# Transposes moved from TensorE to crossbar DMAs, with a deeper pipeline, in a two-layer graph attention kernel

## The chip, the cores and the metric

The kernel runs on one core of one Trainium2 chip. The metric is the device time of one execution in microseconds (us). A core has five engines that run beside one another and meet at semaphores: PE (TensorE, matrix products), DVE (VectorE), ACT (ScalarE), POOL (GpSimd) and SP (SyncE, which here only issues DMAs). The profile calls the weight loads of PE "PEld".

## The reference

There are 64 graphs (B) of 256 nodes (N) with 512 features (D), and an integer adjacency matrix of 256 x 256 for each. Two layers follow each other, and no graph needs another one:

```
h  = relu(layernorm(x))                          # layer 0: one attention over rows
Wh = h @ W;  e = leaky(Wh@a1 [rows] + Wh@a2 [columns])
x  = x + leaky(softmax(where(adj > 0, e, -9e15), axis=1) @ Wh)

h  = relu(layernorm(x))                          # layer 1: 8 heads of 64
q, k, v = h @ Wq + bq, h @ Wk + bk, h @ Wv + bv
p  = softmax(where(adj > 0, q k' / 8, -1e9), axis=-1)
x  = x + relu((p @ v) @ Wo + bo)
```

## The kernel before, in words

**Split numbers.** Every product is made from 16-bit parts. A float32 tile t becomes hi = fp16(t) and lo = fp16(t - hi), and a product a @ b becomes three: a_hi b_hi, a_hi b_lo, a_lo b_hi (`split_product`, lines 350 to 352). So each operand that is made on the chip costs an eviction for hi (on ACT) and one for lo (on DVE).

**Transposes.** The operands h (of both layers), the probabilities p and the attention's output o are needed with their features, or their keys, on the partitions. In the kernel before, PE transposes the float32 tile in blocks of 128 x 128 into the PSUM tile `tr` (`to_transposed` L343, `transpose_probs` L396). `tr` has two banks; ACT casts each bank to hi (L545), DVE subtracts for lo (L688, L691) and frees the bank. One graph has seven such steps: T0 and T1 (h of layer 0 and 1), PT0 to PT3 (two heads each) and OT (o). Each is 8 blocks on PE, 2 evictions on ACT and 2 on DVE.

**Order.** Each engine runs one list of steps, written out by hand in its `body`, unrolled over the iterations. An iteration n works on four graphs: N (load and statistics of graph n+2), A (layer 0 of graph n+1 and the projections of q and k), C (attention of graph n) and W (output of graph n-1). All products except scores and p @ v go through the two banks of `pj` in a fixed order (`PJ_STEPS`). The scores of two heads fill the one tile `lg` (two banks), so `scores(u+1)` waits until DVE has masked `scores(u)`. The steps' names are: WH0, WH1 (h @ W of two row halves), S (the two attention vectors), ZT (layer 0's logits), AT0, AT1 (layer 0's attention times Wh), Q0, Q1, K0, K1 (halves of q and k, features on the partitions), V0, V1, WO0, WO1 (the output's projection).

**Other engines.** DVE masks the scores with a running maximum (L707), takes statistics (L715), writes the normalised h of layer 1 (`hn`, L843), makes the leaky parts (L789, L816) and the result (L831, L836). ACT does the exponentials (L562), the hi parts of the projections, and the normalised h of layer 0 (L554). POOL only adds the residual twice (L320 for `x1`, L327 for `x1_kept`) and makes the norm's factors (L307, L309). SP issues three DMAs per graph: the loads of x and adj, the store of y.

## Time and profile before

| | before |
|---|---|
| runs shown | 3, median 2819.85 us (2819.45 to 2820.94) |
| the profiled execution, its own time | 2819.63 us |
| its span, first to last instruction | 2817.8 us |
| PE / DVE / ACT / POOL busy | 98 % / 76 % / 59 % / 16 % of the span |
| DMA queue of SP | 9.7 % of 16 engines' span, 89.93 MB |
| mean granted TensorE clock | 0.992 of 2.4 GHz |

The span is what the trace covers; 1.8 us of the execution's own time lie around it. Busy time counts instructions with their latency, and matmuls overlap in the pipeline, so 98 % of PE is no peak rate: what a product costs is read from the distance between the starts of two that follow each other. Each graph repeats the same pattern, so one stretch in the middle stands for all.

### The profile page before, as it was taken

The page shows a single profiled execution, that of the slowest core. Times are in us where ns is not written, and L with a number is a line of the kernel's source. Part 1 is how long each engine was busy: PE and PEld are TensorE (multiplying, and loading weights), DVE is VectorE, ACT ScalarE, POOL GpSimd, SP SyncE. Part 2 cuts the span into 40 slices and gives each one's busy share as a digit, 9 for nine tenths or more (in the row PEclk, how much of TensorE's full clock was granted, in tenths as well). Part 3 has the DMA queues.
Part 4 walks back from the last instruction along what each step waited for, and adds up shares of the span by engine and source line. Part 5 has one row for each costly group of instructions (what it writes and reads, how often), then busy time and mean ns, then how long its engine had stood idle before and what let it go on. Part 6 is the DMA issues. An engine that isn't in the chain of part 4 may idle for free.

```text
span 2817.8 us, 65956 instructions
## 1 busy us (share of the span) xinstructions
PE 2757.7 (98%) x26124; PEld 1877.7 (67%) x26124; DVE 2144.1 (76%) x6235; ACT 1654.6 (59%) x4488; POOL 436.9 (16%) x521
## 2 busy tenths in 40 slices
PE   5999999999999999999999999999999999999998
PEld 3667677676666676676766766766767667667665
DVE  5777778778777777787787787777877877877775
ACT  3565655555656656655566566565555655665663
POOL 1111111111111111111111111111111111111110
PEclk8999999999999999999999999999999999999999
DMA  3001001001011010110010100100100100101000
GB/s 112 21 31 39 27 31 39 27 31 39 22 37 34 25 39 28 31 39 28 31 38 27 32 35 24 39 28 31 39 27 32 39 27 31 35 24 39 27 27 24
DMA packets 57042, 94.15 MB, mean 33 GB/s; under 512 B 4768, under 2 KB 21152, under 8 KB 56736
## 3 DMA queue, kind: packets, MB, share of 16 engines
q1 hardware_dynamic: 56736, 89.93, 9.7%
q8 instruction: 209, 3.42, 0.5%
q14 instruction: 97, 0.79, 0.1%
HBM read 56.37 MB, written 33.55 MB: 32 GB/s over the span
## 4 chain that ended last, share of the span: by engine, by line
PE 85%; DVE 10%; ACT 4%; issue 2%; POOL 0%; DMA 0%; DVEq 0%
PE pj L350 19%; PE pj L352 18%; PE pj L351 18%; PE tr L343 7%; PE tr L396 6%; PE lg L384 5%; DVE pt_lo L691 3%; DVE scores_neg L707 2%; PE o_ps L350 2%; PE pj L495 2%; PE o_ps L352 2%; PE o_ps L351 2%; PE pj L500 2%; PE pj L496 2%; DVE wh_lo L699 2%
## 5 line engine op out<-in xcount | busy, mean ns | idle before, releaser
L562 ACT ACTIVATE p_exp<-scores_neg,negmax 128x256 f32<-128x256 f32 x1024 | 507.9, 498 | 233.2 <-DVE negmax L707 233.2
L320 POOL TENSOR_TENSOR x<-relu_part,leak_part 128x512 f32<-128x512 f32 x128 | 160.4, 1274 | 1659.5 <-DVE leak_part L816 1659.5
L707 DVE CUSTOM_DVE_ANT_0 scores_neg<-lg,mask 128x256 f32<-128x256 f32 x1024 | 371.9, 419 | 0.1
L691 DVE TENSOR_TENSOR pt_lo<-tr,pt_hi 128x512 f16<-128x512 f32 x512 | 328.3, 682 | 28.2 <-ACT pt_hi L545 28.2
L545 ACT ACTIVATE pt_hi<-tr 128x512 f16<-128x512 f32 x512 | 276.6, 592 | 109.0 <-PE tr L396 109.0
L350 PE MATMUL pj<-ht_hi,w_hi_q 128*128 128x256 f16 x1024 | 280.7, 274 | 1.5 <-issue 1.5
L351 PE MATMUL pj<-ht_lo,w_hi_q 128*128 128x256 f16 x1024 | 280.6, 274 | 0.0
L352 PE MATMUL pj<-ht_hi,w_lo_q 128*128 128x256 f16 x1024 | 280.5, 274 | 0.0
L351 PE MATMUL pj<-ht_lo,w_hi_k 128*128 128x256 f16 x1024 | 279.1, 273 | 0.0
L350 PE MATMUL pj<-ht_hi,w_hi_k 128*128 128x256 f16 x1024 | 279.1, 273 | 0.0
L352 PE MATMUL pj<-ht_hi,w_lo_k 128*128 128x256 f16 x1024 | 279.1, 273 | 0.0
L396 PE MATMUL tr<-id,p_exp 128*128 128x128 f32 x2048 | 271.5, 275 | 4.9 <-ACT p_exp L562 4.9
L396 PEld LDWEIGHTS tr<-id,p_exp 128*128 128x128 f32 x2048 | 230.2, 141 | 30.7 <-ACT p_exp L562 6.2
L327 POOL TENSOR_TENSOR x_kept<-relu_part,leak_part 128x512 f32<-128x512 f32 x128 | 160.3, 1274 | 468.2 <-DVE y_out L836 468.2
L699 DVE TENSOR_TENSOR wh_lo<-pj,wh_hi 128x512 f16<-128x512 f32 x128 | 88.6, 692 | 182.2 <-ACT wh_hi L601 120.6
L892 DVE SCALAR_TENSOR_TENSOR k_lo<-pj,bias_k,k_hi 128x256 f16<-128x256 f32 x256 | 112.0, 479 | 136.6 <-ACT k_hi L667 136.6
L545 ACT ACTIVATE ht_hi<-tr 128x512 f16<-128x512 f32 x256 | 141.9, 600 | 108.9 <-PE tr L343 108.9
L350 PE MATMUL o_ps<-v_hi,pt_hi 128*128 128x64 f16 x2048 | 200.7, 194 | 1.9 <-DVE pt_lo L691 1.9
L350 PE MATMUL pj<-w_hi_v,ht_hi 128*128 128x512 f16 x512 | 195.2, 381 | 5.8
L352 PE MATMUL o_ps<-v_hi,pt_lo 128*128 128x64 f16 x2048 | 200.1, 193 | 0.0
L351 PE MATMUL o_ps<-v_lo,pt_hi 128*128 128x64 f16 x2048 | 200.1, 193 | 0.0
L667 ACT ACTIVATE k_hi<-pj,bias_k 128x256 f16<-128x256 f32 x256 | 107.5, 471 | 156.5 <-PE pj L352 156.5
(132 smaller groups left out, 7274.8 us busy)
## 6 DMA issues: line engine op xcount, KB each, us to landing
x_in<-in_x_dram SPq DMA_DIRECT2D x64, 512.0 KB, 3.6
out_dram<-y_out SPq DMA_DIRECT2D x64, 512.0 KB, 2.8
adj_in<-in_adj_dram SPq DMA_DIRECT2D x64, 256.0 KB, 2.8
w_raw_gat<-in_L_gnn_W_dram SPq DMA_DIRECT2D x1, 1024.0 KB, 7.1
w_raw_q<-in_L_gnn_Wq_dram SPq DMA_DIRECT2D x1, 1024.0 KB, 10.5
w_raw_k<-in_L_gnn_Wk_dram SPq DMA_DIRECT2D x1, 1024.0 KB, 12.5
w_raw_v<-in_L_gnn_Wv_dram SPq DMA_DIRECT2D x1, 1024.0 KB, 14.6
w_raw_o<-in_L_gnn_Wo_dram SPq DMA_DIRECT2D x1, 1024.0 KB, 15.3
```

Source lines behind the costliest of these rows:

```text
L320: pool.tensor_tensor(x1[:, r, :], relu_part[:, r, :], leak_part[:, r, :], ALU.add).then_inc(x1_done, 1)
L327: pool.tensor_tensor(x1_kept[1 - it.parity][:, r, :], relu_part[:, r, :], leak_part[:, r, :], ALU.add).then_inc(x1_kept_done, 1)
L343: last = pe.transpose(tr[:, bank, c * N + r * P:c * N + (r + 1) * P], source[:, r, (2 * bank + c) * P:(2 * bank + c + 1) * P], id32[:])
L350: pe.matmul(dst, s_hi, m_hi, start=(first and i == 0), stop=False)
L351: pe.matmul(dst, s_hi, m_lo, start=False, stop=False)
L352: last = pe.matmul(dst, s_lo, m_hi, start=False, stop=(final and i == len(pairs) - 1))
L396: last = pe.transpose(tr[:, j, kt * N + r * P:kt * N + (r + 1) * P], p_exp[:, 2 * j + r, kt * P:(kt + 1) * P], id32[:])
L545: act.activation(hi(bank), tr[:, bank, :], func).then_inc(tr_hi, 1)
L562: last = act.activation(p_exp[:, 2 * j + r, :], scores_neg[:, 2 * j + r, :], ACT.Exp, bias=negmax[:, 2 * j + r:2 * j + r + 1], scale=-1.0, ...
L691: dve.tensor_tensor(lo(bank), tr[:, bank, :], hi(bank), ALU.subtract).then_inc(tr_free, 1)
L699: dve.tensor_tensor(lo, pj[:, bank, :], hi, ALU.subtract).then_inc(pj_free, 1)
L707: last = dve.tensor_tensor_reduce(out=scores_neg[:, 2 * j + r, :], in0=lg[:, j, r * N:(r + 1) * N], in1=mask[it.parity][:, r, :], scale=-S ...
```

## The change

All seven transposes of a graph leave PE. The tile is first split into hi and lo in its untransposed form, both halves side by side in one fp16 tile of 128 x 2048 (512 KB), and one DMA, `dma_start_transpose` on SP's queue, writes all sixteen blocks of 128 x 128 transposed into another SBUF tile. So:

- PE loses `to_transposed` and `transpose_probs`; `tr` is gone, and its two PSUM banks give `lg` a second buffer.
- ACT loses the 14 casts of `tr` per graph. It normalises h of layer 1 too (with the relu in it), and leaky is one `Prelu` there, in place of a relu part on ACT and a leaky part on DVE.
- DVE loses the 14 subtractions from `tr`, `z_e`, `leak_part` and `hn`. It gains `p_head`, four copies of 128 x 1024 float32 to fp16.
- POOL gains the rest of the splitting: four `p_remainder`, two `h_head` and `h_remainder`, one `o_head` and `o_remainder`, all 128 x 1024. It adds the residual once (`x1` has three buffers, `x1_kept` is gone).
- SP issues ten DMAs per graph in place of three, each behind waits for its input and for the readers of its destination.
- The order on each engine is new. A pass i works on graphs i to i-6, so the pipeline takes 70 passes for 64 graphs (before, it was four graphs deep and ran 67 iterations). Most tiles between engines get a second buffer. The raw weights are staged through the tiles of the scores and exponentials, so the weights of k, v and o load later.

The core of the diff (the functions that are left out keep their arithmetic and change names and buffers):

```diff
+PJ_ORDER = (("WO1", 6), ("AT1", 3), ("V0", 4), ("V1", 4), ("S", 2), ("WH0", 2), ("ZT", 2), ("WH1", 2), ("Q0", 3),
+            ("K0", 3), ("Q1", 3), ("K1", 3), ("AT0", 2), ("WO0", 5))
+PASSES_BEHIND = 6
...
-        tr = ctx.enter_context(nc.psum_tensor("tr", [P, 2, 512], F32))
-        lg = ctx.enter_context(nc.psum_tensor("lg", [P, 2, 512], F32))
         pj = ctx.enter_context(nc.psum_tensor("pj", [P, 2, 512], F32))
+        lg = ctx.enter_context(nc.psum_tensor("lg", [P, 2, 2, 512], F32))
         o_ps = ctx.enter_context(nc.psum_tensor("o_ps", [P, RT, 512], F32))
 
...
+            def transpose_h0(g):
+                sp.wait_ge(h_lo_done[0], g + 1)
+                need_product(sp, "WH1", g - 1)
+                need_product(sp, "S", g - 1)
+                sp.dma_start_transpose(h0t[:].rearrange("p t r c q -> p (t r c) q"),
+                                       h_parts[0][:].rearrange("p t n -> p (t n)")).then_inc(h0t_landed, 16)
+
+            def transpose_h1(g):
+                sp.wait_ge(h_lo_done[1], g + 1)
+                for step in H1_STEPS:
+                    need_product(sp, step, g - 2)
+                sp.dma_start_transpose(h1t[g % 2][:].rearrange("p t r c q -> p (t r c) q"),
+                                       h_parts[1][:].rearrange("p t n -> p (t n)")).then_inc(h1t_landed[g % 2], 16)
+
+            def transpose_p(g, u):
+                k = 4 * g + u
+                sp.wait_ge(p_lo_done, k + 1)
+                need(sp, pv_done, k - 3)
+                sp.dma_start_transpose(pt[u][:].rearrange("p t j k q -> p (t j k) q"),
+                                       p_parts[k % 2][:].rearrange("p t n -> p (t n)")).then_inc(pt_landed[u], 16)
+
+            def transpose_o(g):
+                sp.wait_ge(o_lo_done, g + 1)
+                need_product(sp, "WO0", g - 1)
+                need_product(sp, "WO1", g - 1)
+                sp.dma_start_transpose(ot[:].rearrange("p t r c q -> p (t r c) q"),
+                                       o_parts[:].rearrange("p t n -> p (t n)")).then_inc(ot_landed, 16)
+
...
+            def body(i):
...
+                if live(i - 6):
+                    store_y(i - 6)
+                if live(i - 4):
+                    transpose_p(i - 4, 0)
+                if live(i - 3):
+                    transpose_h1(i - 3)
+                if live(i - 4):
+                    transpose_p(i - 4, 1)
+                if live(i - 5):
+                    transpose_o(i - 5)
+                if live(i):
+                    load_adj(i)
+                if live(i - 4):
+                    transpose_p(i - 4, 2)
+                    transpose_p(i - 4, 3)
+                if live(i - 1):
+                    transpose_h0(i - 1)
...
+            def h_head(ln, g):
+                pool.wait_ge(hn_done[ln], 2 * (g + 1))
+                if ln == 0:
+                    need(pool, h0t_landed, 16 * g)
+                elif g:
+                    pool.wait_ge(h1t_landed[(g - 1) % 2], 16 * ((g - 1) // 2 + 1))
+                pool.tensor_copy(h_parts[ln][:, 0, :], hn[ln][:].rearrange("p r d -> p (r d)")).then_inc(h_hi_done[ln], 1)
+
+            def h_remainder(ln, g):
+                pool.wait_ge(h_hi_done[ln], g + 1)
+                pool.tensor_tensor(h_parts[ln][:, 1, :], hn[ln][:].rearrange("p r d -> p (r d)"), h_parts[ln][:, 0, :],
+                                   ALU.subtract).then_inc(h_lo_done[ln], 1)
+
+            def residual(g, r):
+                need_evicted(pool, f"AT{r}", g)
+                need(pool, y_done, 2 * (g - 2))
+                pool.tensor_tensor(x1[g % 3][:, r, :], mixed[:, r, :], x_in[g % 2][:, r, :], ALU.add).then_inc(x1_done, 1)
+
+            def p_remainder(g, u):
+                k = 4 * g + u
+                pool.wait_ge(p_hi_done, k + 1)
+                pool.tensor_tensor(p_parts[k % 2][:, 1, :], p_exp[:, k % 2, :, :].rearrange("p j n -> p (j n)"),
+                                   p_parts[k % 2][:, 0, :], ALU.subtract).then_inc(p_lo_done, 1)
+
+            def o_head(g):
+                pool.wait_ge(o_n_done, 2 * (g + 1))
+                need(pool, ot_landed, 16 * g)
+                pool.tensor_copy(o_parts[:, 0, :], o_n[:].rearrange("p r d -> p (r d)")).then_inc(o_hi_done, 1)
+
+            def o_remainder(g):
+                pool.wait_ge(o_hi_done, g + 1)
+                pool.tensor_tensor(o_parts[:, 1, :], o_n[:].rearrange("p r d -> p (r d)"), o_parts[:, 0, :],
+                                   ALU.subtract).then_inc(o_lo_done, 1)
+
+            def body(i):
+                if live(i - 3):
+                    residual(i - 3, 1)
+                    norm_factors(1, i - 3)
+                if live(i - 4):
+                    p_remainder(i - 4, 0)
+                if live(i - 3):
+                    h_head(1, i - 3)
+                    h_remainder(1, i - 3)
+                if live(i - 1):
+                    norm_factors(0, i - 1)
+                if live(i - 4):
+                    p_remainder(i - 4, 1)
+                if live(i - 5):
+                    o_head(i - 5)
+                    o_remainder(i - 5)
+                if live(i - 4):
+                    p_remainder(i - 4, 2)
+                    p_remainder(i - 4, 3)
+                if live(i - 1):
+                    h_head(0, i - 1)
+                    h_remainder(0, i - 1)
+                if live(i - 2):
+                    residual(i - 2, 0)
+
...
+            def project_qk(g, m, half):
+                step = m.upper() + str(half)
+                need_h1(g)
...
+            def probs_times_v(g, u):
+                pe.wait_ge(pt_landed[u], 16 * (g + 1))
+                for r in range(RT):
+                    need_evicted(pe, f"V{r}", g)
...
+            def body(i):
+                if live(i - 6):
+                    project_o(i - 6, 1)
+                if live(i - 3):
+                    mix_rows(i - 3, 1)
+                if live(i - 4):
+                    project_v(i - 4, 0)
+                    scores(i - 4, 2)
+                if live(i - 5):
+                    probs_times_v(i - 5, 1)
+                if live(i - 4):
+                    project_v(i - 4, 1)
+                if live(i - 2):
+                    attention_terms(i - 2)
+                if live(i - 5):
+                    probs_times_v(i - 5, 2)
+                    probs_times_v(i - 5, 3)
+                if live(i - 2):
+                    project_wh(i - 2, 0)
+                    z_logits(i - 2)
+                if live(i - 4):
+                    scores(i - 4, 3)
+                    probs_times_v(i - 4, 0)
+                if live(i - 2):
+                    project_wh(i - 2, 1)
+                if live(i - 3):
+                    project_qk(i - 3, "q", 0)
+                    project_qk(i - 3, "k", 0)
+                    project_qk(i - 3, "q", 1)
+                    project_qk(i - 3, "k", 1)
+                if i == 3:
+                    sum_out_bias()
+                if live(i - 3):
+                    scores(i - 3, 0)
+                if live(i - 2):
+                    mix_rows(i - 2, 0)
+                if live(i - 3):
+                    scores(i - 3, 1)
+                if live(i - 5):
+                    project_o(i - 5, 0)
+
...
+            def z_leaky(g):
+                act.wait_ge(s_hi_done, 2 * (g + 1))
+                need(act, z_exp_done, g)
+                z = product("ZT", g)
+                for jt in range(RT):
+                    last = act.activation(z_e[:, jt, :], z[:, jt * N:(jt + 1) * N], ACT.Prelu, bias=sj_bias[:, jt:jt + 1],
+                                          scale=1 / WS, alpha=LEAK)
+                last.then_inc(pj_free[bank("ZT", g)], 1)
+
+            def mix_leaky(g, r):
+                mixed_rows = product(f"AT{r}", g)
+                need(act, x1_done, 2 * (g - 1) + r + 1)
+                act.activation(mixed[:, r, :], mixed_rows, ACT.Prelu, scale=1 / WS ** 2,
+                               alpha=LEAK).then_inc(pj_free[bank(f"AT{r}", g)], 1)
+
...
+            def p_head(g, u):
+                k = 4 * g + u
+                dve.wait_ge(exp_done, 2 * (k + 1))
+                if k >= 2:
+                    dve.wait_ge(pt_landed[(k - 2) % 4], 16 * ((k - 2) // 4 + 1))
+                dve.tensor_copy(p_parts[k % 2][:, 0, :], p_exp[:, k % 2, :, :].rearrange("p j n -> p (j n)")).then_inc(p_hi_done, 1)
+
+            def body(i):
+                if live(i - 6):
+                    y_result(i - 6, 1)
+                if live(i - 3):
+                    stats_of(1, i - 3, 0)
+                if live(i - 4):
+                    p_head(i - 4, 0)
+                if live(i - 3):
+                    stats_of(1, i - 3, 1)
+                    norm_terms(1, i - 3)
...
```

## Rows read from the trace of the kernel before

**Rows 1.** The page: the span, and each engine's busy time.

```profile
span 2817.8 us, 65956 instructions
PE 2757.7 (98%) x26124; PEld 1877.7 (67%) x26124; DVE 2144.1 (76%) x6235; ACT 1654.6 (59%) x4488; POOL 436.9 (16%) x521
```

**Rows 2.** The page, part 4: who holds the chain that ended last.

```profile
PE 85%; DVE 10%; ACT 4%; issue 2%; POOL 0%; DMA 0%; DVEq 0%
```

**Rows 3.** Busy time by stretches: start:end, each engine's busy us, then PE's clock.

```profile
20.00:40.00 20.00, 7.99 (x47) 3.37 (x45) 8.84 (x26) 9.80 (x15) 4.11 (x5) 0.69 0.22 56
...
1400.00:1443.00 43.00, 42.78 (x410) 29.20 (x409) 33.15 (x99) 25.67 (x70) 6.80 (x8) 1.00 0.11 32
```

**Rows 4.** PE's timeline over one graph: start us, length us, instruction.

```profile
1399.31 0.39 PE L350 MATMUL pj<-w_hi_gat,ht_hi 128*128 128x512 f16 x1
...
1404.50 0.17 PE L462 MATMUL pj<-wa_parts,ht_hi 128*128 128x4 f16 x1
...
1404.91 1.07 PE L396 MATMUL tr<-id,p_exp 128*128 128x128 f32 x8
1405.91 0.28 PE L384 MATMUL lg<-k_hi,q_hi 64*128 64x256 f16 x2
...
1406.77 0.22 PE L479 MATMUL pj<-idbf,mask 128*128 128x128 bf16 x1
...
1407.44 0.38 PE L350 MATMUL pj<-w_hi_v,ht_hi 128*128 128x512 f16 x1
...
1412.88 1.04 PE L396 MATMUL tr<-id,p_exp 128*128 128x128 f32 x8
...
1426.92 0.19 PE L350 MATMUL o_ps<-v_hi,pt_hi 128*128 128x64 f16 x1
...
1427.62 1.07 PE L396 MATMUL tr<-id,p_exp 128*128 128x128 f32 x8
1428.53 0.27 PE L350 MATMUL pj<-ht_hi,w_hi_q 128*128 128x256 f16 x1
...
1442.31 0.39 PE L350 MATMUL pj<-w_hi_gat,ht_hi 128*128 128x512 f16 x1
```

**Rows 5.** Groups by line and shape: busy us, mean ns | idle before. Splits and DVE's parts.

```profile
L691 DVE TENSOR_TENSOR pt_lo<-tr,pt_hi 128x512 f16<-128x512 f32 x512 | 328.3, 682 | 28.2 <-ACT pt_hi L545 28.2
L545 ACT ACTIVATE pt_hi<-tr 128x512 f16<-128x512 f32 x512 | 276.6, 592 | 109.0 <-PE tr L396 109.0
...
L816 DVE SCALAR_TENSOR_TENSOR leak_part<-pj,x_in 128x512 f32<-128x512 f32 x128 | 87.7, 685 | 29.7 <-ACT relu_part L635 29.7
...
L843 DVE TENSOR_SCALAR hn<-x,rstd,shift 128x512 f32<-128x512 f32 x128 | 68.0, 573 | 69.8 <-POOL shift L309 69.8
```

**Rows 6.** The same view, POOL's residual.

```profile
L320 POOL TENSOR_TENSOR x<-relu_part,leak_part 128x512 f32<-128x512 f32 x128 | 160.4, 1274 | 1659.5 <-DVE leak_part L816 1659.5
```

**Rows 7.** Timelines of POOL and DVE: `hn` in the first graph, and in a later one.

```profile
39.28 2.67 POOL L327 TENSOR_TENSOR x_kept<-relu_part,leak_part 128x512 f32<-128x512 f32 x2
...
39.36 2.87 DVE L843 TENSOR_SCALAR hn<-x,rstd,shift 128x512 f32<-128x512 f32 x2 [1.10 <-POOL shift L309]
...
132.40 1.00 DVE L843 TENSOR_SCALAR hn<-x,rstd,shift 128x512 f32<-128x512 f32 x2 [1.09 <-POOL shift L309]
```

**Rows 8.** Timelines of ACT and POOL: from AT1's product to the norm's factors.

```profile
1416.67 0.60 ACT L635 ACTIVATE relu_part<-pj 128x512 f32<-128x512 f32 x1 [0.71 <-PE pj L500]
...
1422.00 0.20 POOL L309 TENSOR_TENSOR shift<-neg_mean,rstd 128x2 f32<-128x2 f32 x1
```

**Rows 9.** The page, part 6: DMA issues, KB each, median us to landing; part 3: SP's queue.

```profile
x_in<-in_x_dram SPq DMA_DIRECT2D x64, 512.0 KB, 3.6
...
adj_in<-in_adj_dram SPq DMA_DIRECT2D x64, 256.0 KB, 2.8
...
q1 hardware_dynamic: 56736, 89.93, 9.7%
```

**Rows 10.** SP's timeline at the start: the longest issue of a small DMA.

```profile
10.80 4.54 SPq L271 DMA_DIRECT2D bias_raw_k<-in_L_gnn_bk_dram  x1
```

More of the change, by code:

```diff
@@ L290, in _ @@
+            for i in range(B + PASSES_BEHIND):
+                body(i)
             sp.wait_ge(y_stored, 16 * B)
@@ L334, in _ @@
+            identities()
+            for i in range(B + PASSES_BEHIND):
+                body(i)
         @block.tensor
         def _(pe):
[L336 to L345 removed]
@@ new lines, in z_logits @@
+            def z_logits(g):
+                pe.wait_ge(mask_done, g + 1)
+                pe.wait_ge(s_lo_done, g + 1)
+                if g == 0:
+                    pe.wait_ge(ident_ready, 2)
+                dst = take_pj("ZT", g)
+                for jt in range(RT):
+                    for r in range(RT):
+                        part = dst[:, jt * N + r * P:jt * N + (r + 1) * P]
+                        pe.matmul(part, mask[g % 4][:, r, jt * P:(jt + 1) * P], idbf[:], start=True, stop=False)
+                        pe.matmul(part, si_hi[:, r:r + 1].to_broadcast([P, P]), id16[:], start=False, stop=False)
+                        last = pe.matmul(part, si_lo[:, r:r + 1].to_broadcast([P, P]), id16[:], start=False, stop=True)
+                last.then_inc(pj_ready, 1)
@@ L567, in bank_of, with product @@
-            def bank_of(it, step):
-                bank, use = it.pj(step)
-                need(act, pj_ready, use + 1)
-                return pj[:, bank, :]
-            def weight_heads(*which):
-                for m in which:
-                    act.wait_ge(w_loaded[m], 16)
-                    act.activation(w_hi[m][:], w_raw[m][:], ACT.Copy, scale=WS).then_inc(w_hi_done, 1)
+            def product(step, g):
+                need_product(act, step, g)
+                return pj[:, bank(step, g), :]
@@ new lines, in mix_leaky, with qk_head @@
+            def mix_leaky(g, r):
[3 more added lines that the diff above has]
+                               alpha=LEAK).then_inc(pj_free[bank(f"AT{r}", g)], 1)
+            def qk_head(g, m, half):
+                step = m.upper() + str(half)
+                hi = (q_hi if m == "q" else k_hi)[g % 2]
+                need(act, lg_ready, 4 * (g - 1))
+                rows = product(step, g)
+                for c2 in range(2):
+                    c = 2 * half + c2
+                    last = act.activation(hi[:, c, :], rows[:, c2 * N:(c2 + 1) * N], ACT.Identity, bias=bias[m][:, c:c + 1])
+                last.then_inc(qk_hi_done, 1)
@@ new lines, in masked_scores @@
+            def masked_scores(g, u, j):
+                k = 4 * g + u
+                dve.wait_ge(lg_ready, k + 1)
+                need(dve, exp_done, 2 * (k - 2) + j + 1)
+                carry_waits(2 * (k % 2) + j)
+                for r in range(RT):
+                    s = 2 * j + r
+                    last = dve.tensor_tensor_reduce(out=scores_neg[:, k % 2, s, :], in0=lg[:, k % 2, j, r * N:(r + 1) * N],
+                                                    in1=mask[g % 4][:, r, :], scale=-SCORE, scalar=-NO_SCORE,
+                                                    op0=ALU.add, op1=ALU.min, accum_out=negmax[:, k % 2, s:s + 1])
+                last.then_inc(masked_done, 1)
@@ L887, in head_chunks @@
-            def head_chunks(it, step, hi, lo, m, half, value):
-                bank, _ = it.pj(step)
-                need(dve, qk_hi_done, value)
-                for c2 in range(2):
-                    c = 2 * half + c2
-                    last = dve.scalar_tensor_tensor(out=lo[:, c, :], in0=pj[:, bank, c2 * N:(c2 + 1) * N],
-                                                    scalar=bias[m][:, c:c + 1], in1=hi[:, c, :], op0=ALU.add, op1=ALU.subtract)
-                last.then_inc(pj_free, 1)
@@ L900 @@
+            for i in range(B + PASSES_BEHIND):
+                body(i)
 _INS = ["x", "adj", "L0_gnn_W", "L0_gnn_a", "L1_gnn_Wq", "L1_gnn_bq", "L1_gnn_Wk", "L1_gnn_bk", "L1_gnn_Wv", "L1_gnn_bv",
```

994 lines of the change are left out of this document (443 added, 551 removed).

## The prediction

> **What bounds the kernel now.** I read the page first, for the engines' shares: PE is busy for 98% of the span and DVE for 76% [rows 1]. Then the chain that ended last: PE holds 85% of it [rows 2]. Then one stretch in the middle: in 43.00 us PE is idle for 0.22, DVE works 33.15, ACT 25.67, POOL 6.80, and the granted clock is 1.00, the 2.4 GHz level [rows 3]. Last PE's timeline, for what one graph costs: the first product of WH0 starts at 1399.31 and in the next graph at 1442.31, so the period is **43.0 us**, and 64 of them make 2752; the other 65.8 of the span are filling and draining [rows 1, 4]. So PE's own list of work bounds each graph. A microsecond taken from that list is worth 64, as long as no other list and no chain of hand-overs becomes longer than what is left.
>
> **The change, part by part.**
>
> *PE.* Seven groups of eight transposes leave. A group costs the distance from its first start to the next product: 1404.91 to 1405.91 is 1.00, 1427.62 to 1428.53 is 0.91 [rows 4]. Seven are 6.4 to 7.0, say 6.7, and the period that PE's work alone allows is 43.0 - 6.7 = **36.3 us**. PE's bubbles today (some tenths at each change of step) are in it. With all of them gone it could be one less, 35.3. The second buffer of `lg` removes a wait for DVE's masking before each `scores`; within the 0.22 of idle time it is worth nothing now. It lets the scores run ahead, and counts as slack for DVE.
>
> *DVE.* It loses 14 subtractions at 328.3/512 = 0.64, three at 0.69 (`z_e` and two leaky parts, priced as L816) and two `hn` (68.0/64 = 1.06 a graph): 9.0 + 2.1 + 1.1 = 12.2 [rows 5]. Four `p_head` of 1024 columns come. `hn`, 512 columns from SBUF to SBUF, takes 0.53, so 0.53 and 1.06 are the ends; I take 0.8, hence 3.2. DVE's list falls from 33.15 to about 24.2.
>
> *ACT.* 14 casts at 276.6/512 = 0.54 go, 7.6 in all [rows 5]; two normalisations come that are dearer than what DVE paid for `hn`, and the leaky parts stay one instruction each. ACT ends near 20 of 36. It costs nothing: PE's list covers it, and would have to fall below 20 for ACT to count.
>
> *POOL.* A tensor-tensor operation of 512 columns takes 1.27 [rows 6], so one of 1024 about 2.55. Seven remainders are 17.9, two residuals 2.5, the norm's factors about 2. Three casts of 1024 columns read one operand instead of two; I take half the price, 1.3 each, 3.9 in all (ends 0 and 2.55 each). POOL goes from 6.8 to about **26.3** (22 to 30), below 36.3 by itself.
>
> *POOL against DVE.* In the first graph `hn` meets POOL's `x1_kept`: the pair of DVE instructions takes 2.87, beside POOL's pair of 2.67. In a later graph, with POOL idle, the same pair takes 1.00 [rows 7]. So a DVE instruction of this kind, all operands in SBUF, waits for the POOL instruction that is running: 0.94 each against POOL instructions of 1.27, 74% of one. Today they hardly meet. After the change POOL is busy for 26.3 of some 37.5 us (0.70) with instructions of 2.55, and DVE has 11 whose operands are all in SBUF (four `p_head`, the mask, four for p0's hi and lo, two `y_result`; for the last four the trace has no meeting, I count them in). If they arrive at random, each waits half a POOL instruction in 0.70 of the cases: 11 x 1.27 x 0.70 = 9.8. DVE's list is then 34.0, still under 36.3. The ends are 0 and 11 x 1.88 = 20.7.
>
> *The transposes.* No row shows one. The nearest is the load of x: the same 512 KB, 3.6 from issue to landing [rows 9]. As a pace, seven one after the other are 25 us of 36.3. Bounds come from the queue's packets: 9.7% of 16 engines' 2817.8 us over 56736 packets is 0.077 us for one, of 89.93 MB / 56736 = 1585 bytes. At that rate of bytes, 512 KB take 331 packets on 16 engines, 1.6 us; if each piece of 256 bytes (the row of one block) is a packet at the same price, 2048 packets take **9.9 us**. I take 3.6, because it is measured for these bytes, and keep 1.6 and 9.9. For this price the Trainium skill has two answers. "DMA: Bandwidth & Descriptors", section "Latency and other measured facts", has 261 GB/s for one kernel's DMA transposes; by that 512 KB take an estimated 2.0 us and the sum stays. "VectorE: DVE Perf Modes", section "The three transpose paths", has 1309 ns for one block of 128 x 128; by that, taken sixteen times, one DMA is an estimated 21 us and the kernel near 9,500. No run here shows either yet.
>
> *SP's queue.* Seven issues are added. The x load's issue is short; the longest one of a small DMA held SP for 4.54, while other loads were in flight [rows 10]. Seven at that price are 32, below 36.3, so I cost SP at nothing; beyond 5.2 each it would bind. SP runs in order: while `transpose_h1` waits for POOL, the DMAs of p1, o, adj, p2, p3 and h0 queue behind it; adj and x have a whole pass of slack, the p's have not.
>
> *The new hand-over.* One chain must fit inside a pass: AT1's product, second in PE's pass, to Q0 of the same graph. ACT's eviction, POOL's residual, statistics and factors took 1416.67 to 1422.20 before, 5.5, with a leaky part in it that now goes [rows 8]. Behind it POOL has `p_remainder(0)` 2.55, then `h_head` 1.3 and `h_remainder` 2.55: 11.9 in all. In that time PE does V0, V1, WH0, WH1 (1407.44 to 1412.88 is 5.44 a pair), S 0.41, ZT 0.67, two scores at 0.86 and four p @ v at 0.70: 10.9 + 0.4 + 0.7 + 1.7 + 2.8 = 16.5 [rows 4]. That leaves 4.6 for the DMA. At 3.6 PE waits for nothing, at 7 for 2.4. I take half of that, **1.2 us** a pass. The first p's DMA, ahead of h1's on SP, can start 5.5 + 2.55 = 8.1 after AT1 and is read behind three of those projections, two scores, three p @ v, S and ZT, 13.1 after it: 5.0 of room. o, h0 and the other p's are read a good part of a pass later.
>
> *Filling and draining.* The pipeline has 70 passes for 64 graphs, not 67 for 64, and each hand-over through a DMA lengthens the passes that have little to cover it. Ends: 66 as now, and 66 + 3 x 36 = 174. The first and last passes hold few steps, so I take the lower third, 100. The weights of k, v and o, which now load behind the splits of others, fall into the first passes and are in it. During such gaps the clock falls (0.69 in the stretch 20 to 40 [rows 3]); that is part of what the 66 measured.
>
> *Clock.* In the steady stretch it is 1.00 with PE idle for 0.22 in 43 [rows 3]; waits near 1 us a pass should leave it, at no cost. If they don't, the products run at the 1.2 GHz level, at twice the distance, and all is lost; that belongs to the slow side below.
>
> **Sum.** 36.3 + 1.2 = 37.5 us a graph; 64 x 37.5 + 100 = 2500 of span, and 1.8 around it, near 2502. The profiled execution took 2819.63, 0.2 under the median of the runs, so nothing needs to be scaled. I say 2500.
>
> **Rivals.**
>
> *DVE becomes the bound through POOL.* For it: rows 7's pair lost 74% of each POOL instruction and not half, since both were released by the same event; many of the new meetings are released so, too (`p_head` frees `p_remainder`). 11 x 1.88 x 0.70 = 14.5 gives DVE 38.7 a graph; with POOL busy for 0.85, 17.6 and 41.8. Middle 40.2: 64 x 40.2 + 100 = 2673, say 2675. Against it: 34.0 by random meetings. The Trainium skill, "SBUF — State Buffer", says that the loser of the port shared by DVE and GpSimd blocks fully, and that two SBUF inputs count; by that the four uncertain instructions stay in the 11. The pair in rows 7 agrees for one input.
>
> *The crossbar's pace binds: slower.* If one transpose holds the queue longer than 36.3/7 = 5.2 us, the DMAs set the period; from (2820 - 100)/64/7 = **6.07 us** the kernel is slower than before. At 7 us: 64 x 49 + 100 = 3236, say 3240; at 9.9, 4535. For it: pieces of 256 bytes, and the 9.9 above. Against it: plain DMAs of these bytes at 3.6.
>
> *Block by block: far slower.* If each of the 16 blocks paid a transfer's fixed part: 3.6 for 512 KB and 2.8 for 256 KB give 2.0 fixed [rows 9], so 16 x 2.0 = 32 us a transpose, 224 a graph, over 14,000. The rule of 1309 ns above points this way. Against it: one instruction per transpose, and blocks that need not wait for each other.
>
> *No gain.* The hand-overs give back just what PE lost: a period of 42.4, within 0.2% of before.
>
> **How the numbers follow.** Forecast 0.55, DVE and POOL 0.20, the crossbar's pace 0.18, block by block 0.04, no gain 0.03. A measurement of this kernel tells 0.2% (5.6 us) from no change. Faster 0.55 + 0.20 = 0.75, same 0.03, slower 0.22. The forecast's own range is 2350 (35.3 a graph and 90) to 2650 (a chain late by 3.5 us). For 8 in 10 I add the DVE rival (up to 41.8: 2775), no gain, and the nearest part of the crossbar's pace, up to 6.45 us each, 2990. What is left out is above.
>
> **What would show it.** Right: a period of 36 to 39 between two WH0, PE without `tr`, transposes that land in 3 to 5 us, DVE's `p_head` longer than 0.8 where POOL works, Q0 as the step that waits. Wrong: SP's queue always busy with PE waiting for DMAs (pace); PE waiting for DVE with DVE near 100% (the port); a clock below 0.9 in the steady stretch.

## The result and the profile after

The changed kernel takes **2459.55 us** (median of 4 runs, 2458.91 to 2460.26) against 2819.65 for the kernel before in the same measurement: a ratio of **0.8723**, 95% interval 0.8708 to 0.8738. The prediction was 2500.

The page of the changed kernel: span, busy time, SP's queue (packets, MB, share of 16 engines), the chain that ended last, and DMA issues with KB each and median us to landing.

```profile
span 2457.1 us, 61676 instructions
PE 2340.2 (95%) x22540; PEld 1492.6 (61%) x22540; DVE 1892.2 (77%) x5595; ACT 1281.2 (52%) x3720; POOL 1502.5 (61%) x1033
DMA packets 988875, 328.81 MB, mean 134 GB/s; under 512 B 936608, under 2 KB 952992, under 8 KB 988576
q1 hardware_dynamic: 988576, 324.87, 66.2%
PE 55%; DVE 18%; issue 10%; POOL 7%; ACT 6%; DMA 2%; SPq 0%; POOLq 0%; ACTq 0%; DVEq 0%
x_in<-in_x_dram SPq DMA_DIRECT2D x64, 512.0 KB, 4.4
...
pt<-p_parts SPq DMA_TRANSPOSE x256, 4.4
...
h0t<-h_parts SPq DMA_TRANSPOSE x64, 4.7
```

Beside [rows 1, 2, 9]: PE holds 55% of the chain, where it held 85%, and POOL works 61% of the span, where it worked 16%. The transposes land as a load of the same 512 KB does. Their packets are small: of the 936608 under 512 bytes, 917504 have 256, which is 2048 for each of 448 transposes.

The same kernel by windows (start:end, length, busy us of PE, PEld, DVE, ACT, POOL, then PE's clock and the DMA share):

```profile
1200.00:1400.00 200.00, 195.16 (x1890) 127.16 (x1891) 159.89 (x473) 107.94 (x316) 127.53 (x87) 1.00 0.67 134
```

And its DVE timeline at two passes, 43 graphs apart:

```profile
415.45 0.67 DVE L723 TENSOR_SCALAR mask<-adj_in 128x512 bf16<-128x512 int32 x1
2012.76 0.67 DVE L723 TENSOR_SCALAR mask<-adj_in 128x512 bf16<-128x512 int32 x1
```

(2012.76 - 415.45) / 43 = **37.15 us a graph**, where it was 43.0; 64 of them leave about 80 of the span for filling and draining, where it was 66. So 64 x 5.85 = 374 were gained, and 14 given back at the ends. In a graph PE is idle for 0.9 (195.16 of 200), DVE works 29.7, ACT 20.1, POOL 23.7. The granted clock is 1.00, its upper level of 2.4 GHz.

PE's waits in the changed kernel (total us, times, longest), then POOL's, and one of DVE's that follows from it:

```profile
PE pj L401 <- DVE v_lo L719: 24.8, 61, 1.7
...
PE pj L401 <- DVE q_lo L784: 12.2, 53, 0.2
```

```profile
POOL x L340 <- DVE y_out L832: 366.5, 61, 10.1
DVE stats L732 <- POOL x L340: 95.8, 65, 4.3
```

None of PE's is large, and none that comes back each pass is for h1's transpose; but POOL stands 5.7 us a pass with its residual, waiting for `y_out` of three graphs ago (`x1` has three buffers). DVE's statistics wait for that residual in turn, 1.5 us a pass, and the `v_lo` that PE waits for stands behind them in DVE's list.

What POOL costs DVE stands in the groups by line. Before:

```profile
L806 DVE SCALAR_TENSOR_TENSOR p_lo<-p,z_inv,p_hi 128x256 f16<-128x256 f32 x128 | 55.7, 476 | 0.0
...
L800 DVE TENSOR_SCALAR p_hi<-p,z_inv 128x256 f16<-128x256 f32 x128 | 39.4, 350 | 2.3
...
L868 DVE TENSOR_SCALAR mask<-adj_in 128x512 bf16<-128x512 int32 x64 | 27.3, 427 | 2.2
...
L782 DVE TENSOR_TENSOR si_lo<-s_terms,si_hi 128x2 f16<-128x2 f32 x64 | 10.3, 161 | 23.2 <-ACT sj_bias L605 23.2
```

After:

```profile
L810 DVE CAST p_parts<-p_exp 128x1024 f16<-128x1024 f32 x256 | 262.1, 1024 | 2.6 <-DMA pt<-p_parts 2.0 <-ACT p_exp L638 0.5
L775 DVE SCALAR_TENSOR_TENSOR p_lo<-p,z_inv,p_hi 128x256 f16<-128x256 f32 x128 | 147.7, 1154 | 0.0
L756 DVE TENSOR_TENSOR si_lo<-s_terms,si_hi 128x2 f16<-128x2 f32 x64 | 92.1, 1439 | 0.0
L771 DVE TENSOR_SCALAR p_hi<-p,z_inv 128x256 f16<-128x256 f32 x128 | 91.2, 713 | 2.2
...
L832 DVE SCALAR_TENSOR_TENSOR y_out<-y_out,x 128x512 f32<-128x512 f32 x128 | 88.6, 692 | 4.4
L723 DVE TENSOR_SCALAR mask<-adj_in 128x512 bf16<-128x512 int32 x64 | 42.2, 659 | 4.3 <-DMA adj_in<-in_adj_dram 4.3
```

The same work takes longer where POOL runs beside it: two `p_lo` 0.68 each, two `p_hi` 0.36, `si_lo` 1.28, the mask 0.23, and four `p_head` 0.39 (against 0.63, the shortest): 5.2 us a graph. One meeting, in the timelines of POOL and DVE:

```profile
1233.13 2.18 POOL L334 TENSOR_TENSOR h_parts<-hn,h_parts 128x1024 f16<-128x1024 f32 x1
...
1233.86 1.48 DVE L756 TENSOR_TENSOR si_lo<-s_terms,si_hi 128x2 f16<-128x2 f32 x1
```

`si_lo` has two columns to work on, and ends with POOL's remainder, 1235.34 and 1235.31.

### The profile page after: what moved, and what is told of

It is laid out like the page before. It is cut to its first block, busy times and chain, and to the rows that moved or that the text cites. A ratio compares the mean times of both kernels' runs of the same rounds, so it can differ in the third digit from the quotient of the medians.

```text
span 2457.1 us, 61676 instructions
## 1 busy us (share of the span) xinstructions
PE 2340.2 (95%) x22540; PEld 1492.6 (61%) x22540; DVE 1892.2 (77%) x5595; ACT 1281.2 (52%) x3720; POOL 1502.5 (61%) x1033
## 2 busy tenths in 40 slices
DMA packets 988875, 328.81 MB, mean 134 GB/s; under 512 B 936608, under 2 KB 952992, under 8 KB 988576
## 4 chain that ended last, share of the span: by engine, by line
PE 55%; DVE 18%; issue 10%; POOL 7%; ACT 6%; DMA 2%; SPq 0%; POOLq 0%; ACTq 0%; DVEq 0%
PE pj L401 17%; PE pj L403 16%; PE pj L402 16%; PE lg L490 4%; DVE p_lo L775 3%; POOL x L340 3%; DVE p_parts L810 3%; POOL rstd L320 3%; ACT wh_hi L585 3%; DVE q_lo L784 2%; DVE stats L732 2%; DVE y_out L827 2%; DVE y_out L832 2%; DVE p_hi L771 2%; DVE v_lo L719 2%
## 5 line engine op out<-in xcount | busy, mean ns | idle before, releaser
L345 POOL TENSOR_TENSOR p_parts<-p_exp,p_parts 128x1024 f16<-128x1024 f32 x256 | 556.2, 2173 | 65.2 <-DVE p_parts L810 65.2
L401 PE MATMUL pj<-h1t,w_hi_q 128*128 128x256 f16 x1024 | 279.6, 273 | 14.2 <-DVE q_lo L784 12.2
L334 POOL TENSOR_TENSOR h_parts<-hn,h_parts 128x1024 f16<-128x1024 f32 x128 | 276.7, 2162 | 10.2
L403 PE MATMUL pj<-h1t,w_lo_q 128*128 128x256 f16 x1024 | 279.6, 273 | 0.0
L402 PE MATMUL pj<-h1t,w_hi_q 128*128 128x256 f16 x1024 | 279.6, 273 | 0.0
L403 PE MATMUL pj<-h1t,w_lo_k 128*128 128x256 f16 x1024 | 279.1, 273 | 0.0
L402 PE MATMUL pj<-h1t,w_hi_k 128*128 128x256 f16 x1024 | 279.1, 273 | 0.0
L401 PE MATMUL pj<-h1t,w_hi_k 128*128 128x256 f16 x1024 | 279.1, 273 | 0.0
L810 DVE CAST p_parts<-p_exp 128x1024 f16<-128x1024 f32 x256 | 262.1, 1024 | 2.6 <-DMA pt<-p_parts 2.0
L401 PE MATMUL pj<-w_hi_gat,h0t 128*128 128x512 f16 x512 | 196.8, 384 | 25.7 <-DVE v_lo L719 24.8
L401 PE MATMUL o_ps<-v_hi,pt 128*128 128x64 f16 x2048 | 200.1, 193 | 18.8 <-ACT z_e L598 10.5
L403 PE MATMUL o_ps<-v_hi,pt 128*128 128x64 f16 x2048 | 199.7, 193 | 0.0
L402 PE MATMUL o_ps<-v_lo,pt 128*128 128x64 f16 x2048 | 199.6, 193 | 0.0
```

The lines of the kernel that those rows point to most:

```text
L334: pool.tensor_tensor(h_parts[ln][:, 1, :], hn[ln][:].rearrange("p r d -> p (r d)"), h_parts[ln][:, 0, :], ALU.subtract).then_inc(h_lo_done ...
L345: pool.tensor_tensor(p_parts[k % 2][:, 1, :], p_exp[:, k % 2, :, :].rearrange("p j n -> p (j n)"), p_parts[k % 2][:, 0, :], ALU.subtract). ...
L401: pe.matmul(dst, s_hi, m_hi, start=(i == 0), stop=False)
L402: pe.matmul(dst, s_hi, m_lo, start=False, stop=False)
L403: last = pe.matmul(dst, s_lo, m_hi, start=False, stop=(i == len(pairs) - 1))
L810: dve.tensor_copy(p_parts[k % 2][:, 0, :], p_exp[:, k % 2, :, :].rearrange("p j n -> p (j n)")).then_inc(p_hi_done, 1)
```

## The experiments

All were timed against the kernel before (ratio with its 95% interval). The period, in us a graph, is read from DVE's mask instructions, as above. "After" and "before" name the kernel that was edited. Marks `...` stand for what is left out of a diff.

| run | us | ratio | period |
|---|---|---|---|
| changed kernel | 2459.55 | 0.8723 (0.8708 to 0.8738) | 37.15 |
| few transposes (before) | 2791.75 | 0.9902 (0.9886 to 0.9919) | 42.56 |
| narrow evictions (before) | 2767.63 | 0.9819 (0.9805 to 0.9834) | 42.22 |
| both (before) | 2610.87 | 0.9264 (0.9250 to 0.9278) | 39.74 |
| products left out (after) | 2363.75 | 0.8384 (0.8372 to 0.8397) | 35.71 |
| fourth x1 (after) | **2414.63** | 0.8569 (0.8558 to 0.8581) | 36.42 |
| fourth x1, products left out (after) | 2294.72 | 0.8142 (0.8128 to 0.8156) | 34.58 |
| one lg buffer (after) | 2700.10 | 0.9578 (0.9564 to 0.9593) | 40.96 |
| memset for p's low half (after) | 2497.04 | 0.8857 (0.8844 to 0.8871) | 37.75 |
| the same, o held back (after) | 2422.11 | 0.8596 (0.8582 to 0.8611) | 36.51 |
| h1 transposed twice (after) | 2622.75 | 0.9313 (0.9297 to 0.9329) | 39.65 |
| h0 transposed twice (after) | 2462.37 | 0.8737 (0.8725 to 0.8749) | 37.14 |
| all transposed twice (after) | 2823.09 | 1.0014 (1.0005 to 1.0023) | 42.54 |

### What bound the kernel before: PE's list, or more

**Few transposes.**

```diff
-                    for c in range(2):
-                        for r in range(RT):
+                    for c, r in blocks_of(bank):     # all four the first time, then one
                             last = pe.transpose(tr[:, bank, ...
```

> The kernel before with most of its PE transposes left out: after the banks have been filled once, each bank gets one transpose of 128x128 instead of four, so later tiles hold old blocks and the result is another; all evictions, waits and orders stay. PE theory: each of 7 groups falls from 0.95 to about 0.25 us, 43.0 - 4.9 = 38.1 a graph, 64 x 38.1 + 66 = 2504 us: taking PE time away is the gain, with no DMA, no second buffer and no new order. Rival theory (the old order with single buffers and the bank evictions would hold the kernel near where it was, and the gain came from the new orders): 2650 to 2800.

Measured: 2791.75, 0.44 us a graph gained of about 4.9 taken from PE. The rival range (2650 to 2800) holds, and the prediction's price falls with it: a microsecond taken from PE's list alone was not worth 64. The windows and the chain of this run show what came in its place:

```profile
1200.00:1400.00 200.00, 184.77 (x1722) 116.36 (x1720) 154.53 (x449) 120.85 (x332) 30.57 (x36) 1.00 0.10 32
```

```profile
DVE 40%; PE 28%; ACT 17%; issue 10%; POOL 4%; DMA 0%; ACTq 0%; POOLq 0%; DVEq 0%
```

PE now idles 15 of 200 us, and the chain runs over DVE, ACT and PE in turn: DVE holds 40% of it, though it is busy for only 33 of 42.6.

**Narrow evictions, and both cuts.** On ACT and on DVE:

```diff
-                        dve.tensor_tensor(lo(bank), tr[:, bank, :], hi(bank), ALU.subtract).then_inc(tr_free, 1)
+                        dve.tensor_tensor(lo(bank)[:, 0:n], tr[:, bank, 0:n], hi(bank)[:, 0:n],
+                                          ALU.subtract).then_inc(tr_free, 1)      # n = 512 the first time, then 128
```

> The kernel before with its 14 evictions of a transpose bank cut, on ACT and on DVE, from 512 columns to 128 after each tile has been written once (so the other three quarters of a transposed tile stay old); PE's transposes are all there. About 0.4 us x 14 = 5.5 us less on DVE and 5 us less on ACT a graph. PE theory (PE's own list is what binds before): 2819 us, within 0.5%. Rival theory, from the run with few transposes (a chain of evictions and hand-overs in the old order binds as tightly as PE): still no more than 1 to 2% faster, because PE's list is also tight.

> The kernel before with both cuts: one transpose a bank instead of four, and evictions of 128 columns instead of 512. PE's list falls to 38.1 us, DVE's to about 27.5, ACT's to about 21 a graph. Theory A (two lists and their hand-overs were equally tight before, so both have to shrink; then PE's list binds again): 64 x 38.1 + 66 = 2504 us, up to 2560. Theory B (the old order, with one buffer for the scores and with steps of neighbouring graphs waiting for each other, binds near 42.6 us a graph whatever the lists hold, so the new orders are what released the gain): 2690 to 2790.

Measured: 0.78 us a graph for the narrow evictions alone, 3.26 for both, where the two parts alone add up to 1.22. Narrow alone is 1.8% faster, where the PE theory said 2819 and the rival 1 to 2%. PE's instructions are the same as before, so its list had bubbles in it that its 98% hid. The windows and the chain of the run with narrow evictions:

```profile
1200.00:1400.00 200.00, 199.86 (x1915) 138.09 (x1914) 133.37 (x458) 102.82 (x334) 30.75 (x36) 1.00 0.09 30
```

```profile
PE 98%; DVE 1%; ACT 0%; issue 0%; DMA 0%; POOL 0%; SPq 0%; DVEq 0%
```

Here PE is the bound pure, at 42.22. From the start of a group of transposes to the next product it takes 0.87 in four of the seven groups (1400.08 to 1400.95 in its timeline is one) and 0.91, 0.97 and 1.00 in the others, 6.4 in all. So without them the list is 42.22 - 6.4 = **35.8 us**, or 36.1 if each group is counted at 0.87. With both cuts the time, 2610.87, lies between the two theories (up to 2560, from 2690), so neither held. PE still idles 8 of 200 us, waiting above all for `hn`, `s_terms`, `si_lo` and `q_lo`; two of its waits:

```profile
PEld tr L351 <- DVE hn L864: 63.0, 64, 8.9
PE pj L486 <- DVE si_lo L803: 44.7, 64, 1.7
```

So with three quarters of the transposes off PE and about half of the evictions' time off DVE (an eviction of 128 columns takes 0.29, one of 512 0.68), the old order gives 3.3 of the 5.85 that the change gained; neither cut alone gives more than 0.8. What of the rest is the work still left in place and what the other buffers and orders, these runs don't part.

### What binds the changed kernel

**A fourth buffer of x1.**

```diff
-        x1 = [sb(f"x1_{i}", [P, RT, D], F32) for i in range(3)]
+        x1 = [sb(f"x1_{i}", [P, RT, D], F32) for i in range(4)]
...
-                need(pool, y_done, 2 * (g - 2))
+                need(pool, y_done, 2 * (g - 3))
```

> The changed kernel with a fourth buffer of x1, so POOL's first residual no longer waits for y_result of three graphs ago (POOL waits 5.7 us a pass there). PE theory: POOL has 13 us of slack a pass and the time stays within 0.5% of 2460; at most -0.8 us a pass (PE's whole idle time), 2410. Rival theory (POOL's chain AT1, residual, norm, h1 is on the path): the chain starts 2 us earlier each pass and the time falls by 1 to 3%, 2390 to 2435.

Measured: 2414.63, 0.73 us a graph less. This is the fastest run that leaves no arithmetic out, 0.98 of the changed kernel. Its windows, its chain, and what is left of PE's wait for `v_lo`:

```profile
1200.00:1400.00 200.00, 198.88 (x1968) 126.41 (x1966) 158.79 (x484) 108.27 (x316) 128.55 (x87) 1.00 0.69 137
```

```profile
PE 71%; DVE 9%; POOL 8%; issue 6%; DMA 3%; ACT 2%; SPq 0%; POOLq 0%; DVEq 0%; ACTq 0%
```

```profile
PE pj L401 <- DVE v_lo L719: 1.7, 1, 1.7
```

PE works 198.88 of 200: 36.42 x 0.994 = 36.2, PE's list found a second way. Both expectations meet in this run: the gain is nearly all of PE's idle time, and it came through the chain that starts with POOL's residual. The wait for `v_lo`, 24.8 us in all before, is gone.

**Products left out, and left out with the fourth x1.**

```diff
-                    last = pe.matmul(dst, s_lo, m_hi, start=False, stop=(i == len(pairs) - 1))
+                    if terms == 3:                        # 2 for WH, V and WO
+                        last = pe.matmul(dst, s_lo, m_hi, start=False, stop=end)
```

> The changed kernel with 24 products of 512 columns a graph left out: the term low half of the rows x high half of the weight in WH, V and WO (so those six products are less exact). PE theory (PE's own list sets the period of 36.8 us): 24 x 0.2157 = 5.2 us a graph less, period 31.6, 64 x 31.6 + 102 = 2124 us; up to 2200 if DVE, which is 29.0 busy with its waits for POOL, or a hand-over starts to be felt. Rival theory (DVE's waits for POOL, or the new hand-overs through the DMAs, already set the period and PE is only near it): 2400 to 2460, with PE's idle time grown by about the 5 us.

> The changed kernel with the fourth buffer of x1 and with the 24 products a graph left out, as in the run with products left out. PE theory for this pair (with x1 freed, PE's list alone is left): 36.1 - 5.2 = 30.9 a graph, 64 x 30.9 + 102 = 2080 us, up to 2150. Rival theory (the second bound at 35.3 us that the earlier run met is DVE with its waits for POOL, and not the wait of POOL's residual for y_result): 2290 to 2365, with DVE close to 100% of a stretch or PE waiting for v_lo and q_lo.

Measured: 2363.75 and 2294.72, periods of 35.71 and 34.58, where PE's list alone allows some 31. The first lies between its two theories, the second in the rival's range. So PE's list is the longest in the changed kernel, but other bounds lie close beneath it: taking 5.2 off PE gave 1.44, and with x1 freed 1.84. One part of what holds the first run is x1 (1.13 of it). With x1 freed PE waits for DVE (PE's waits and the windows of the second run):

```profile
PE pj L402 <- DVE v_lo L721: 79.1, 62, 3.1
PE pj L402 <- DVE q_lo L786: 49.9, 56, 1.1
```

```profile
1200.00:1400.00 200.00, 182.40 (x1915) 118.83 (x1913) 173.41 (x502) 113.11 (x332) 134.24 (x92) 1.00 0.73 149
```

DVE is busy for 87%, its waits for POOL included, and `v_lo` and `q_lo` free the banks of `pj` that PE needs. How much of the 3.6 us between 34.6 and 31 is DVE's work and how much the meetings with POOL was not taken apart.

**One buffer of lg.**

```diff
-                need(pe, masked_done, 2 * (k - 1))
+                need(pe, masked_done, 2 * k)
...
-                            last = pe.matmul(lg[:, k % 2, j, r * N:(r + 1) * N], ...
+                            last = pe.matmul(lg[:, 0, j, r * N:(r + 1) * N], ...
```

> The changed kernel with the scores' second buffer undone: each scores step waits until the masking of the one before it is done. In the trace of the changed kernel masking of the first pair ends at 1217.65 where scores 1 start at 1216.56, and that of the third at 1238.35 where scores 3 start at 1236.25: 1.1 + 2.1 = 3.2 us a pass that nothing else covers, so about 36.8 + 3.2 = 40.0 and 2660 us (2560 to 2700). The prediction's reading (the second buffer removes a wait that is worth nothing and is slack for DVE only): 2460, within 0.5%.

Measured: 2700.10, at the upper end of the 2560 to 2700, 3.81 us a graph more, two thirds of the whole gain. 3.5 of it is one wait of PE, for the masking of the scores before:

```profile
PE lg L490 <- DVE negmax L800: 222.4, 128, 2.7
```

Had the two PSUM banks of `tr` not come free, most of the gain would have been lost, in this order of steps at least.

### DVE behind POOL

**Memset for the low half of p; then the same with o held back.**

```diff
-                pool.tensor_tensor(p_parts[k % 2][:, 1, :], p_exp[:, k % 2, :, :]..., p_parts[k % 2][:, 0, :], ALU.subtract)
+                pool.memset(p_parts[k % 2][:, 1, :], 0.0)
```

> The changed kernel with POOL's four remainders of p (2.17 us each) replaced by a memset of the low half to zero, so the low half of the attention weights is left out; a memset reads nothing from SBUF and should be about 1 us. PE theory: DVE's waits behind POOL lie in DVE's slack, so the time stays within 1% (2435 to 2460), while DVE's busy time falls from 29.0 to about 25 to 27 us a graph. Rival theory (DVE waiting for POOL sets the period, as the prediction's rival had it): the period falls with it by 2 to 4 us, 2200 to 2330 us.

Measured: 2497.04, **slower** by 0.6 us a graph, with 4.9 us less work on POOL (0.95 instead of 2.17, four times). Neither theory had that (2435 to 2460, or 2200 to 2330). In the timelines of POOL, DVE and PE of this run:

```profile
1224.30 2.19 POOL L354 TENSOR_TENSOR o_parts<-o_n,o_parts 128x1024 f16<-128x1024 f32 x1
...
1224.42 2.21 DVE L770 TENSOR_SCALAR p_hi<-p,z_inv 128x256 f16<-128x256 f32 x1
...
1228.17 0.27 PE L400 MATMUL pj<-h1t,w_hi_q 128*128 128x256 f16 x1 [1.10 <-DVE q_lo L783]
```

POOL reaches o's remainder sooner and starts it 0.12 ahead of DVE's second `p_hi`, which ends 0.14 behind it: 2.21 for 0.35 of work. `q_lo` comes late, and Q1 waits 1.10. So I held o back until `p_hi` is through:

```diff
                 pool.wait_ge(o_n_done, 2 * (g + 1))
+                if live(g + 3):
+                    pool.wait_ge(p0_hi_done, 2 * (g + 4))
```

> The run with POOL's memset once more (the low half of p left out), and POOL's cast of o now also waits until DVE has finished both heads of p0 two graphs later, so that it no longer meets them; nothing else is changed. In the memset run POOL, being faster, ran o's remainder beside p0's second head: it took 2.21 instead of 1.12 us, q_lo came later and Q1 waited 1.10 us a pass. Collision theory (what DVE loses behind POOL costs nothing, except where it stands ahead of an eviction that PE waits for): Q1's wait falls to about 0.2 and the time from 2497 to about 2440, at most 2460. Rival theory (the memset run was slower for another reason, for instance a later x1 or the memsets themselves): 2490 or more; if the wait I add is itself in the way, above 2510.

Measured: 2422.11, 75 us less than the memset run and 18 below the 2440 that I gave, by an added wait alone. Q1's wait is gone from PE's list, and `p_hi` is back at its price of before:

```profile
L772 DVE TENSOR_SCALAR p_hi<-p,z_inv 128x256 f16<-128x256 f32 x128 | 44.7, 349 | 2.2
```

So it is the place of a meeting that counts, not the sum. Of the 5.2 us a graph that DVE loses to POOL in the changed kernel, most cost nothing, since PE idles for only 0.9 there; but the meeting ahead of `q_lo` cost the memset run a wait of 1.1 and 1.24 of its period (37.75 against 36.51). The same wait with the real remainders was not tried.

### The transposes as DMAs

**h1 twice, h0 twice.** The first of the two goes into a spare tile:

```diff
+                sp.dma_start_transpose(h1_spare[:]..., h_parts[1][:]...).then_inc(h1_spare_landed, 16)
                 sp.dma_start_transpose(h1t[g % 2][:]..., h_parts[1][:]...).then_inc(h1t_landed[g % 2], 16)
```

> The changed kernel with one more DMA transpose of h_parts[1] into a spare tile, issued on SP just ahead of the real one. Hand-over theory (h1's transpose is the one with little room: it lands about 0.8 us before Q0 needs it): delayed by one issue and one transfer, 2 to 3 us, Q0 waits 1.2 to 2.3 us a pass, +77 to +147, so 2535 to 2605 us, with the wait shown at Q0 for h1t. Rival theory (any added transpose costs the same, because the queue's pace or SP sets the time): the same addition as with h0 doubled. If the pass has slack that I do not see: 2460.

> The changed kernel with one more DMA transpose of h_parts[0] into a spare tile, issued on SP just ahead of the real one, which is read almost a pass later. Hand-over theory: nothing waits for it, 2455 to 2470 us. Rival theory (pace of the queue or of SP): one eighth more transposes, +2 to +3 us a pass, 2590 to 2650 us.

Measured: 2622.75 with h1 and 2462.37 with h0. The hand-over theory holds: the same load costs 2.50 us a pass in one place and nothing in the other. PE's wait in the first run, in all and in one pass of its timeline:

```profile
PEld pj L407 <- DMA h1t<-h_parts: 162.6, 64, 3.9
```

```profile
1402.72 0.28 PE L407 MATMUL pj<-h1t,w_hi_q 128*128 128x256 f16 x1 [2.27 <-DMA h1t<-h_parts]
1402.84 0.27 PE L408 MATMUL pj<-h1t,w_hi_q 128*128 128x256 f16 x1
...
1403.45 0.42 PE L407 MATMUL pj<-h1t,w_hi_q 128*128 128x256 f16 x1
1403.66 0.42 PE L408 MATMUL pj<-h1t,w_hi_q 128*128 128x256 f16 x1
```

The 163 us added are above my 147, and the clock is why. In this pass it falls to its lower level, 1.2 GHz, right behind Q0's wait (0.50 from 1403.5 to 1406.5), and products start 0.21 apart in place of 0.11. Of 44 passes in the middle 29 show no such fall, and their period is 38.95, 1.8 more than in the changed kernel and inside what I gave; the 15 with a fall take 41.05. The room is there, too: in the changed kernel `h1t` lands 0.7 us ahead of Q0 on the mean of 45 graphs (0.05 to 1.4), and in the passes without a fall a landing that comes 2.6 later behind POOL's remainder makes Q0 wait 2.0.

**All twice.** Each of the seven steps as above, into two spare tiles in turn.

> The changed kernel with every DMA transpose done twice, first into a spare tile: 14 a graph. Measures what one costs as a pace. If the packets' time is the price (66% of 36.8 us for 7 of them and the plain loads, about 3.1 us each), 14 take 43 us and with the loads about 46 a graph: 3050 us. If SP's hold of about 2 us each is the price and the transfers overlap, 28 us fit inside a pass, and only the h1 and first p hand-overs are later by 2 to 3 us: 2550 to 2650 us. At 4.4 us each, one after the other (issue to landing): 62 a graph, about 4050 us.

Measured: 2823.09, 42.54 a graph, in between the first two prices. SP's queue and the chain of this run, from its page, and two of SP's holds, from its timeline:

```profile
q1 hardware_dynamic: 1920416, 559.81, 108.8%
...
PE 46%; SPq 17%; DMA 14%; POOL 11%; DVE 7%; issue 4%; ACT 0%; POOLq 0%; DVEq 0%; ACTq 0%
```

```profile
1210.21 1.90 SPq L264 DMA_TRANSPOSE spare<-p_parts  x1
1212.16 2.65 SPq L287 DMA_TRANSPOSE pt<-p_parts  x1
```

14 transposes fit into 42.54 us, so one costs at most **3.0 us** of the queue's pace, at its largest load (the plain transfers and a clock of 0.94, where the changed kernel has 1.00, share in the 42.54), and 2.57 of SP on the mean (35.9 over 14 holds from 1198.97 to 1240.69). Seven are at most 21 and 18 of 37.15. The transfers' pace was far from binding; only this run, with twice as many, is as slow as the kernel before.

## Why the prediction was right, and where it was wrong

**PE's list without transposes: 36.3.** Right. 35.8 and 36.2 were measured in two ways. The seven groups cost 6.6 in the kernel before (mean of 30 graphs), and 0.8 of the 43.0 were bubbles, most of them outside the groups, that went when the evictions became shorter.

**"PE's own list of work bounds each graph. A microsecond taken from that list is worth 64."** Wrong as a reading of the kernel before, though the sentence's condition ("as long as no other list and no chain of hand-overs becomes longer") names why. Taken alone it was worth 0.44 of 4.9: a chain through DVE and ACT stood at 42.6, 0.4 beneath PE's 43.0. Rows 3 gave DVE as 33 of 43, and I read the rest as slack. The run with few transposes shows that it was not: with 10 of 42.6 idle, DVE held the largest part of the chain. The forecast came out because the change also took 14 evictions, and the waits of the old order, away; that was no merit of this step.

**The second lg buffer: nothing.** The step that was most wrong. That PE is idle for only 0.22 [rows 3] holds for the old order; in the new one a single buffer costs 3.81. I noted the buffer as slack for DVE and did not ask what the new order would cost without it. The price is not in the rows of before. It did not hurt the number, since the change brings the buffer.

**The DVE list.** 24.2 forecast; 29.7 less the 5.2 of waits is 24.5. **Waits for POOL:** 9.8 forecast, 5.2 measured. The two `y_result`, which I counted in, meet nobody (692 ns as before, POOL is waiting then). `si_lo`, of two columns, I had left out, and it pays most, 1.28 each. **ACT** near 20: 20.1. **POOL** 26.3 (22 to 30): 23.7, as a remainder takes 2.17 and not 2.55 and a cast 1.05 and not 1.3.

**A transpose: 3.6, kept between 1.6 and 9.9.** 4.4 to 4.7 to landing with SP's hold in it, at most 3.0 as a pace. Its packets are pieces of 256 bytes, as the upper bound had it, but not at the 0.077 us that a packet of 1585 bytes costs: they take 0.023 each on the mean of the 917504 in the trace. At no more than 3.0 us, 512 KB pass at 172 GB/s or more. The Trainium skill, "DMA: Bandwidth & Descriptors", section "Latency and other measured facts", has 261 GB/s of one kernel, which was the nearer of its two answers. The Trainium skill, "VectorE: DVE Perf Modes", section "The three transpose paths", has 1309 ns for a block; that is no price for each of 16 blocks in one DMA, as it would make an estimated 21 us, seven times what was measured.

**SP at nothing.** Right: a hold of 2.2 us each on the mean, and 2.6 with all transposes doubled, where 5.2 would have bound.

**The hand-over to Q0: a wait of 1.2 us.** The sum of the waits was nearly right (37.15 less 35.8 or 36.2 is 1.0 to 1.4), their place was not, so the 1.2 was luck. Q0 does not wait for `h1t`: the chain leaves the DMA 5.3 us and not 4.6, of which it takes 4.6 on the mean, and 0.7 of room is left. What cost 0.73 was a wait that I did not price at all, POOL's residual for `y_done` three graphs back. The diff shows it, and the prediction does not speak of it.

**Filling and draining: 100.** About 80. **The clock** stayed at 1.00 in the steady stretch, as forecast.

So of the 43 us between 2500 and the measured span of 2457, 22 are the period (37.5 against 37.15) and 20 the ends.

**The rivals.** The crossbar's pace needed 5.2 us each and found at most 3.0; block by block falls with it. The rival by POOL's port was right in its mechanism: a DVE instruction with two SBUF inputs, even of two columns, goes from 0.16 to 1.44 us. The Trainium skill, "SBUF — State Buffer", section "Who interferes with whom", says that such an instruction contends with a GpSimd instruction that reads SBUF, and this trace agrees. As a bound it did not reach the 38.7 to 41.8 that the rival gave: DVE works 29.7 with its waits. By its place it reached PE in the memset run.

## What to carry to other kernels

A busy share of 98% says that an engine is hardly ever idle, not that it alone sets the period: before a list is shortened, ask which chain comes next, and test it by leaving the work out in place. Where two lists are tight, cutting either gives almost nothing, and cutting both gives more than the sum (0.44 and 0.78 against 3.26 here). And a hand-over that shows no wait in the trace may still have little room (0.7 us for h1): doubling the load at that place tells it in one run (2.5 us a pass for h1, none for h0). Part of such a price can be the clock, so the passes at its upper level are to be read apart.

## What the runs showed of the hardware that I had not expected

- DVE work on 128 x 2 elements took 1.44 us beside POOL and 0.16 without, more than the 0.69 of an eviction of 512 columns.
- A POOL with less work made the kernel slower (2497 against 2460), since its next instruction then met DVE at a worse place; one added wait took 75 us away.
- SP is held for 1.3 to 4.6 us (2.2 on the mean) by the issue of a 512 KB transpose in the changed kernel, and up to 5.1 (2.6) with all transposes doubled, where the load of x holds it for 0.38 on the mean in the changed kernel.
- In the run with h1 transposed twice, waits of PE of some 2 to 3 us a pass went with a clock at its lower level for a part of 15 of 44 passes; a pass with such a fall took 2.1 us longer.
- Packets of 256 bytes inside SBUF cost about 0.023 us of a DMA engine each, a third of the 0.077 that the packets of the plain transfers, 1585 bytes on the mean, cost in the kernel before.
